# Alternate score units scaled by GpSimd and summed by accumulating DMAs, and the feed-forward weights quantised one piece per head

### Which function is being tuned?

```python
def attention(x, w_qkv, w_o):          # x is layernorm(input)
    ...
    scores = jnp.einsum('bqhd,bkhd->bhqk', q, k) / jnp.sqrt(jnp.float32(D_HEAD))
    probs = jax.nn.softmax(scores, axis=-1)
    values = jnp.einsum('bhqk,bhkd->bhkd', probs, v)   # sums probs over the queries q
    ...
def ffn(x, w1, b1, w2, b2):            # x is layernorm(x)
    def bit_quant(w):
        scale = jnp.maximum(jnp.mean(jnp.abs(w)), 1e-8)
        w_ternary = jnp.clip(jnp.round(w / scale), -1.0, 1.0)
        return w + jax.lax.stop_gradient(w_ternary - w)
    h = jax.nn.gelu(jnp.einsum('bsd,fd->bsf', x, bit_quant(w1)) + b1, approximate=False)
    return jnp.einsum('bsf,df->bsd', h, bit_quant(w2)) + b2
x = x + layernorm(attention(layernorm(x), w_qkv, w_o))
x = x + layernorm(ffn(layernorm(x), w1, b1, w2, b2))
```

### Which lines change?

Of the units, the even ones up to 12 are still scaled by ScalarE and added by GpSimd (into `pool_sum`). The odd ones up to 13 are scaled by GpSimd with a `tensor_scalar` of 128x2048, and from unit 3 on added into `dma_sum` by a DMA that accumulates in SBUF and that GpSimd issues. TensorE sums both tiles and units 14 and 15, so still four groups of rows a head; in the last head it sums units 8 to 15. There are seven buffers. Quantising takes place inside heads 1 to 14, 256 columns a head (768 in head 1), its results are stored to DRAM, and SyncE loads them back before the feed-forward network, w1 into `k_hi` and `k_lo`, w2 into `w2_hi` and `w2_lo`, which now lie where buffers 0 and 1 of `probs` are; the last head does not use these two buffers.

```diff
-    BUF = [0, 1, 2, 3, 4, 5, 0, 1, 2, 3, 4, 0, 1, 2, 3, 5]
-    BUFS = 6
-    SCALED = 13
-    SCALED_LAST = 9
+    BUFS = 7
+    BUF = [2, 3, 4, 5, 6, 0, 1, 2, 3, 4, 5, 6, 0, 1, 4, 5]
+    BUF_LAST = [2, 3, 4, 5, 6, 2, 3, 4, 5, 6, 2, 3, 4, 5, 6, 2]
+    BY_ACT = [0, 2, 4, 6, 8, 10, 12]
+    BY_DMA = [1, 3, 5, 7, 9, 11, 13]
+    BY_PE = [14, 15]
...
+            sp.wait_ge(s_ready, 2 * UNITS * LAST)
+            sp.dma_start(k_hi[:, 0, :].bitcast(F32), w_quantised[0][0]).then_inc(w1_loaded, 16)
+            sp.dma_start(k_lo[:, 0, :].bitcast(F32), w_quantised[0][1]).then_inc(w1_loaded, 16)
+            sp.wait_ge(c_added, LAST)
...
+            def quantise(m, first, width, stored, before):
...
+                pool.dma_start(w_quantised[m][:, :, bass.ds(first, width)].rearrange("l p n -> p l n"),
+                               quantised[:, :, 0:width].bitcast(F32)).then_inc(quantised_stored, 16)
...
+            def add_by_dma(h, u, buf):
+                i = BY_DMA.index(u)
+                scaled, added = SCALES * h + i + 1, 16 * (ADDS * h + i - 1)
+                if i > 1:
+                    wait_apart((pool_scaled, scaled), (dma_added, added))
+                else:
+                    wait_apart((pool_scaled, scaled))
+                pool.dma_start(dma_sum[:, :], probs[:, buf[u], :], accum_op=ALU.add).then_inc(dma_added, 16)
...
-                for u in range(1, SCALED_LAST if last else SCALED):
-                    add_scaled(h, u)
+                for u in BY_DMA_LAST if last else BY_DMA:
...
+                    pool.tensor_scalar(dma_sum[:, :] if u == BY_DMA[0] else probs[:, buf[u], :], probs[:, buf[u], :],
+                                       rinv[:, u % RING:u % RING + 1], 1.0, ALU.mult, ALU.mult).then_inc(pool_scaled, 1)
+                    if u != BY_DMA[0]:
+                        add_by_dma(h, u, buf)
+                        add_scaled(h, u - 1, buf)
+                    if u == 3 and not first:
                         pool.wait_ge(c_added, h)
                         split_value_output(h, par)
-                    if u == 8 and not (last_but_one or last):
+                    if u == 7 and quantises:
+                        quantises()
+                    if u == 9 and not (last_but_one or last):
                         pool.wait_ge(q_ready, 4 * h + 4)
                         split_query_key(h + 2, par)
...
-            pool.wait_ge(thresholds, 3)
-            pool.wait_ge(s_ready, 2 * UNITS * LAST)
-            for i in range(2 * FFN_PIECES):
-                quantise(i)
...
             def column_sums(h):
                 pe.wait_ge(exp_done, 2 * UNITS * (h + 1) + 2)
-                sum_scaled(h, sum_bank, True)
-                for u in BY_PE:
-                    ins = sum_unit(h, u, sum_bank, False, u == BY_PE[-1])
-                ins.then_inc(c_added, 1)
+                for u in BY_PE[:-1]:
+                    sum_unit(h, u, BUF, sum_bank, u == BY_PE[0])
+                sum_pool_adds(h, sum_bank, False)
+                sum_dma_adds(h, sum_bank, False)
+                sum_unit(h, BY_PE[-1], BUF, sum_bank, False, True).then_inc(c_added, 1)
```

More of the change, by code:

```diff
@@ L63, in sandwich_block @@
     FFN_PIECES = HC * DFF // BANK
-    PIECE_ORDER = list(range(2 * FFN_PIECES))
+    QP = BANK // 2
     CHUNK = 2 * P
@@ L72, in sandwich_block @@
     SUM_SLOT, TURN_SLOT = 1, 2
-    BUF = [0, 1, 2, 3, 4, 5, 0, 1, 2, 3, 4, 0, 1, 2, 3, 5]
-    BUFS = 6
-    SCALED = 13
-    SCALED_LAST = 9
-    ADDS = SCALED - 1
-    BY_PE = list(range(SCALED, UNITS))
-    BY_PE_LAST = list(range(SCALED_LAST, UNITS))
+    BUFS = 7
[4 more added lines that the diff above has]
+    BY_PE = [14, 15]
+    BY_ACT_LAST = [0, 2, 4, 6]
+    BY_DMA_LAST = [1, 3, 5, 7]
+    BY_PE_LAST = list(range(8, UNITS))
+    SCALES = len(BY_ACT)
+    ADDS = SCALES - 1
+    GROUPS = 2 + len(BY_PE)
     RING = 8
@@ L85, in sandwich_block, with before_in_buffer @@
     SUM_PAIR = (2 * SUM_SLOT + 2) % PAIRS
-    def before_in_buffer(r):
+    def before_in_buffer(r, last):
+        mine = BUF_LAST if last else BUF
         for d in range(1, UNITS + 1):
-            if BUF[(r - d) % UNITS] == BUF[r]:
-                return (r - d) % UNITS, r - d < 0
+            u = (r - d) % UNITS
+            if (mine if r >= d else BUF)[u] == mine[r]:
+                return u, r - d < 0
     with ExitStack() as ctx:
@@ L117, in sandwich_block @@
         wo_raw = sb("wo_raw", [P, HID])
+        with nc.sbuf_tensor("probs", [P, BUFS, TOKENS], F32) as probs, \
+                nc.sbuf_tensor("pool_sum", [P, TOKENS], F32) as pool_sum, \
+                nc.sbuf_tensor("dma_sum", [P, TOKENS], F32) as dma_sum:
+            pass
         w2_hi = sb("w2_hi", [P, FT, HID], F32R)
         w2_lo = sb("w2_lo", [P, FT, HID], F32R)
-        with nc.sbuf_tensor("probs", [P, BUFS, TOKENS], F32) as probs, \
-                nc.sbuf_tensor("weighted_sum", [P, TOKENS], F32) as weighted_sum:
-            pass
         hidden = sb("hidden", [P, 2, TOKENS])
@@ L127, in sandwich_block @@
         x_stage = sb("x_stage", [P, 2, BT, HID])
+        quantised = sb("quantised", [P, 2, BANK], F32R)
         c_row = sb("c_row", [P, BANK])
@@ L203, in sandwich_block @@
         c_added = sem("c_added")
-        weighted_read = sem("weighted_read")
-        probs_scaled = sem("probs_scaled")
-        weighted_added = sem("weighted_added")
+        pool_sum_read = sem("pool_sum_read")
+        dma_sum_read = sem("dma_sum_read")
+        act_scaled = sem("act_scaled")
+        pool_scaled = sem("pool_scaled")
+        pool_added = sem("pool_added")
+        dma_added = sem("dma_added")
         c_row_done = sem("c_row_done")
@@ L223, in sandwich_block @@
         quant_step = sem("quant_step")
-        piece_done = sem("piece_done")
+        w1_quantised = sem("w1_quantised")
+        w2_quantised = sem("w2_quantised")
+        quantised_stored = sem("quantised_stored")
+        w1_loaded = sem("w1_loaded")
+        w2_loaded = sem("w2_loaded")
         x_again = [sem(f"x_again{i}") for i in range(2)]
@@ L242, in sandwich_block @@
         w2_pieces = w2_in.rearrange("p (s f) d -> s p (f d)", f=BANK // HID)
+        w_columns = [w1_in.rearrange("p c f -> p (c f)"), w2_in.rearrange("p f d -> p (f d)")]
+        w_quantised = [nc.dram_tensor(f"w{m + 1}_quantised", (2, P, HC * DFF), F32, kind="Internal").ap()
+                       for m in range(2)]
         block = ctx.enter_context(nc.Block())
@@ L282, in _, with raw_weights @@
                 sp.dma_start(ffn_raw[:, i % 2, :], src).then_inc(piece_loaded[i % 2], 16)
-            with sp.Fori(2, HEADS) as h:
-                query_key_weights(h)
-                value_output_weights(h - 1)
-            value_output_weights(LAST)
[L289 to L293, removed]
+            def raw_weights(m, first, width, before):
+                need(sp, (w1_quantised, w2_quantised)[m], before)
+                sp.dma_start(ffn_raw[:, m, 0:width], w_columns[m][:, bass.ds(first, width)]).then_inc(piece_loaded[m], 16)
+            sp.wait_ge(abs_done, 2 * FFN_PIECES)
+            raw_weights(1, 0, BANK, 0)
+            raw_weights(0, 0, QP, 0)
+            with sp.Fori(1, HEADS // 2 - 1) as it:
+                query_key_weights(2 * it)
+                value_output_weights(2 * it - 1)
+                raw_weights(0, QP * it, QP, it)
+                query_key_weights(2 * it + 1)
+                value_output_weights(2 * it)
+                raw_weights(1, BANK - QP + QP * it, QP, it)
+            query_key_weights(LAST - 1)
+            value_output_weights(LAST - 2)
+            raw_weights(0, HC * DFF - QP, QP, HEADS // 2 - 1)
+            query_key_weights(LAST)
+            value_output_weights(LAST - 1)
+            value_output_weights(LAST)
+            sp.wait_ge(quantised_stored, 16 * (HEADS - 1))
+            sp.wait_ge(s_ready, 2 * UNITS * LAST)
+            sp.dma_start(k_hi[:, 0, :].bitcast(F32), w_quantised[0][0]).then_inc(w1_loaded, 16)
+            sp.dma_start(k_lo[:, 0, :].bitcast(F32), w_quantised[0][1]).then_inc(w1_loaded, 16)
+            sp.wait_ge(c_added, LAST)
+            sp.dma_start(w2_hi[:, :, :].bitcast(F32).rearrange("p f d -> p (f d)"), w_quantised[1][0]).then_inc(w2_loaded, 16)
+            sp.dma_start(w2_lo[:, :, :].bitcast(F32).rearrange("p f d -> p (f d)"), w_quantised[1][1]).then_inc(w2_loaded, 16)
             for b in range(XB):
                 if b == 0:
-                    sp.wait_ge(weighted_read, HEADS)
+                    sp.wait_ge(dma_sum_read, HEADS)
                 need(sp, tr_ready, 2 * b - 2)
@@ L343, in _ @@
             split_value_output(0, 0)
[L345 to L375, removed]
-                else:
-                    then(last)
@@ L379, in add_scaled, with wait_apart @@
[L379 to L385, removed]
-                for u in range(1, SCALED_LAST if last else SCALED):
-                    add_scaled(h, u)
-                    if u == 2 and not (isinstance(h, int) and h == 0):
```

(125 more changed lines are left out.)

### What did one profiled run look like?

How to read it: one execution, slowest core, us unless ns; L and a number is a source line. 1 busy time by engine, 2 the same in 40 slices (tenths; PEclk the granted TensorE clock), 3 DMA queues, 4 the chain that set the end, 5 groups by cost and what they waited for, 6 DMA issues and landing times.

```text
span 1459.3 us, 19811 instructions
## 1 busy us (share of the span) xinstructions
PE 1295.9 (89%) x6498; PEld 1004.1 (69%) x6498; DVE 1050.5 (72%) x2025; ACT 1125.3 (77%) x1534; POOL 1076.7 (74%) x385
## 2 busy tenths in 40 slices
PE   5779999999999999999999999999999999922997
PEld 4556777776767677776777676767677776612997
DVE  7776778786878777777777687768787777713863
ACT  3888979797979798888979797979798988601442
POOL 4594959595968779695959595959788685996543
PEclk9999999999999999999999999999999999975999
DMA  2100000000000000000000000000000000001001
GB/s 98 43 22 8 8 1 15 1 8 8 7 7 7 8 7 7 7 8 7 7 5 9 1 13 1 7 8 7 7 7 1 22 1 0 9 29 51 23 15 37
DMA packets 15972, 19.77 MB, mean 14 GB/s; under 512 B 1440, under 2 KB 11808, under 8 KB 15904
## 3 DMA queue, kind: packets, MB, share of 16 engines
q1 hardware_dynamic: 15904, 19.01, 4.1%
HBM read 16.91 MB, written 2.10 MB: 13 GB/s over the span
## 4 chain that ended last, share of the span: by engine, by line
PE 45%; ACT 21%; issue 13%; DVE 12%; POOL 8%; ACTq 0%; DMA 0%; POOLq 0%; DVEq 0%
PE ps_s L455 28%; PE ps_x L455 12%; ACT probs L731 9%; ACT probs L739 9%; DVE qmax L905 7%; PE ps_s L510 4%; POOL weighted_sum L382 3%; ACT v_hi L754 1%; ACT k_hi L701 1%; DVE negmax L909 1%; POOL tmp L366 1%; POOL tmp L367 1%; DVE stats L828 1%; PE ps_s L548 1%; POOL tmp L368 1%
## 5 line engine op out<-in xcount | busy, mean ns | idle before, releaser
L382 POOL TENSOR_TENSOR weighted_sum<-probs,weighted_sum 128x2048 f32<-128x2048 f32 x188 | 867.8, 4616 | 290.0 <-ACT probs L739 276.1
L905 DVE TENSOR_REDUCE qmax<-ps_s 128x1 f32<-128x1024 f32 x512 | 625.8, 1223 | 288.2 <-PE ps_s L455 276.7
L731 ACT ACTIVATE probs<-ps_s,negmax 128x1024 f32<-128x1024 f32 x512 | 567.0, 1118 | 163.4 <-DVE negmax L909 155.4
L455 PE MATMUL ps_s<-k_hi,q_hi 128*128 128x512 f32 x1024 | 422.5, 413 | 78.6 <-ACT probs L731 74.8
L455 PE MATMUL ps_s<-k_lo,q_hi 128*128 128x512 f32 x1024 | 401.6, 392 | 0.0
L455 PE MATMUL ps_s<-k_hi,q_lo 128*128 128x512 f32 x1024 | 401.4, 392 | 0.0
L739 ACT ACTIVATE probs<-probs,rinv 128x2048 f32<-128x2048 f32 x188 | 379.9, 2021 | 0.0
L455 PEld LDWEIGHTS ps_s<-k_hi,q_hi 128*128 128x128 f32 x1024 | 192.8, 188 | 199.2 <-ACT probs L731 134.4
L455 PEld LDWEIGHTS ps_s<-k_hi,q_lo 128*128 128x128 f32 x1024 | 192.9, 188 | 43.1
L455 PEld LDWEIGHTS ps_s<-k_lo,q_hi 128*128 128x128 f32 x1024 | 193.4, 189 | 32.0
L930 DVE SCALAR_TENSOR_TENSOR acc<-ps_x,c_col,acc 128x256 f32<-128x256 f32 x248 | 108.1, 478 | 1.4 <-PE ps_x L455 1.0
(11 more groups left out here) (125 smaller groups left out, 1691.9 us busy)
## 6 DMA issues: line engine op xcount, KB each, us to landing
wqk_raw<-in_w_qk SPq DMA_DIRECT2D x16, 256.0 KB, 2.6
ffn_raw<-in_w SPq DMA_DIRECT2D x16, 256.0 KB, 3.2
acc<-in_x SPq DMA_DIRECT2D x4, 512.0 KB, 5.7
wv_raw<-in_w_v SPq DMA_DIRECT2D x16, 128.0 KB, 2.0
wo_raw<-in_w_o SPq DMA_DIRECT2D x16, 128.0 KB, 2.0
x_stage<-in_x SPq DMA_DIRECT2D x4, 512.0 KB, 4.8
out<-acc SPq DMA_DIRECT2D x8, 256.0 KB, 2.1
b<-in_b SPq DMA_DIRECT2D x1, 128.0 KB, 6.6
```

Of the source, the lines that this page charges most:

```text
L382: pool.tensor_tensor(weighted_sum[:, :], probs[:, BUF[u], :], weighted_sum[:, :], ALU.add).then_inc(weighted_added, 1)
L455: ins = pe.matmul(ps, a, b, start=first and i == 0, stop=last and i == n - 1)
L731: act.activation(probs[:, BUF[r], j * PAIR:(j + 1) * PAIR], score_pair(r, j), ACT.Exp, bias=negmax[:, r % 2:r % 2 + 1], scale=1.0, accum_o ...
L905: dve.tensor_reduce(qmax[:, r % 2, j:j + 1], score_pair(r, j), AX_X, ALU.max).then_inc(qmax_done, 1)
```

### How long did it take before?

| | before |
|---|---|
| median of three runs | 1462.01 us |
| the profiled execution | 1461.09 us, span 1459.3 us |
| TensorE busy | 1295.9 us (89%) |
| VectorE busy | 1050.5 us (72%) |
| ScalarE busy | 1125.3 us (77%) |
| GpSimd busy | 1076.7 us (74%) |
| mean granted TensorE clock | 0.978 of full speed |
| one head, 584.28 to 662.68 us | 78.4 us: TensorE 73.78, VectorE 58.80, ScalarE 67.33, GpSimd 60.22 busy |
| the stretch 1289.5 to 1333.7 us | 44.2 us: GpSimd 41.46 busy, the other three 0.00 |

### What did the forecast say?

It took the `rstd` wait at the end of attention and a latency loop in middle heads as the bounds, with GpSimd becoming fullest: 1462 - 47 + 7 = 1422 us, between 1396 and 1470; faster 0.80.

### What happened to the run time?

New time over old: 1.007, so slower.

The changed kernel takes 1472.32 us (median of six runs, 1468.2 to 1474.64) against 1461.99 us before: a ratio of 1.007, 95% interval 1.0055 to 1.0085. It is slower by about 10 us. The profiled execution of the kernel after has a span of 1470.8 us against 1459.3.

What follows compares the result with a forecast made beforehand.

Steps and rivals of the forecast that it cites:

- the wait for `rstd` at the end of attention would go: End of attention: VectorE's 47.38 us wait nearly all goes, about 46 us, perhaps 1 us of slow clock behind it.
- the reload of the quantised weights would be hidden: After attention: reloading the quantised weights can start during the last head and should be hidden.
- a middle head runs at a latency loop of about 4.5 us a unit: Middle head: scores, maximum and the exponential freeing their ring place set the pace, about 4.5 us a unit.
- taking six scalings a head off ScalarE gives at most 1 us a head: Middle head: ScalarE loses six scalings but already waits in some units; 0.5 us a head expected, at most 1 us.
- a scaling by GpSimd costs 2.4 to 3 us: GpSimd in a head: each of seven scalings of 2048 elements takes 2.4 to 3 us, so 17 to 21 us.
- a head's piece of quantising costs 4.7 us: GpSimd in a head: quantising adds 4.7 us, giving 54 to 58 us of a head of 77.8.
- eight DMA issues: GpSimd in a head: eight DMA issues, which no row prices, have 20 us left for them.
- units 7 to 13 would run behind: Within a head: GpSimd's 17.24 us pause at the start stays, but units 7 to 13 then run behind.
- the column sums, which need the last accumulating DMA: End of a head: this wait is nothing or 3 us; net of ScalarE's gain 0.5 us a head.
- the 7 us that the sum had: Heads: net loss of 0.5 us a head, 7 us in 14 heads, added to the forecast.
- The way to the slower side that the prediction named: GpSimd: scaling at 6.3 us, some 88 us a head, 14 heads 10 us longer, about 1560 us; slower overall 0.17.

### Why was the prediction wrong?

The main cause of the measured 1472 us, 0.7% slower: the quantising that left the end of attention was put into GpSimd's work in front of units 9 and 10, whose buffers units 14 and 15 of the same head need. The heads grew by 61.7 us together (14.4 in head 1, 47.3 in heads 2 to 14), and that is more than the 45.5 us that the end gave. With the same quantising merely put behind unit 13, head 1 took 76.7 us instead of 91.6, no exponential waited, and the kernel took 1437 us instead of 1472; with nothing moved but a 2.7 us split of weights from behind unit 9 to behind unit 13, the kernel took 1429 us instead of 1472.

- That the wait for `rstd` at the end of attention would go, for 46 to 47 us: right. It fell from 47.38 to 0.57 us, and the stretch from the last column sums to the end by 45.5 us. With all quantising put back to the end that stretch is 39 us longer than with it behind unit 13.
- That the reload of the quantised weights would be hidden: right. From 1290 us on no engine of the changed kernel waits for a DMA.
- That a middle head runs at a latency loop of about 4.5 us a unit and that taking six scalings a head off ScalarE gives at most 1 us a head: right in its result. ScalarE's busy time in a head fell from 67.3 to 56.2 us, but with the last accumulating DMA of a head issued later heads 2 to 13 take 77.2 to 78.6 us, as before. Only the start up to head 0's column sums is shorter, by 5.9 us in the changed kernel.
- That a scaling by GpSimd costs 2.4 to 3 us: less, 2.08 us. That a head's piece of quantising costs 4.7 us: too small. It held GpSimd for 7.5 us, since an instruction of half the width takes more than half the time (a subtraction 0.74 us on 256 columns, 1.26 us on 512) and a store is issued behind it. The prediction left eight DMA issues unpriced; there are seven a head, 0.8 to 0.9 us each. GpSimd's busy time in head 6 is 57.8 us with them and about 53 without, where the prediction had 54 to 58 us without them. That GpSimd is not simply full is shown by its pause of 11 us at the next head's start.
- That units 7 to 13 would run behind, and that this would be felt at the column sums, which need the last accumulating DMA, for 0.5 us a head net: this is the step that failed. GpSimd ran behind as said, but the consumer that comes first is another: the exponential of unit 15 needs unit 10's buffer. There the loss was 3.6 us a head in heads 2 to 14, of which in head 6 about 2.5 us are the wait and 1.7 us the lower clock that TensorE was granted behind it (0.65 for 4.9 us). The column sums waited for the DMA in one head only, 3.3 us in head 14. Head 1, in which 768 columns are quantised in a row, was not worked out at all and cost 14.4 us. Together this is 61.7 us in the heads against the 7 us that the sum had, and it turned the sign.
- The way to the slower side that the prediction named, a scaling at 6.3 us and 88 us of GpSimd's time a head, did not occur. (Its own terms, 60.2 - 28 + 44 + 4.7, add up to 81 us, not 88, as long as the DMA issues have no price.) The kernel did become slower, but by a cause that the prediction had not listed.

A second cost stood behind the first. With quantising put behind unit 13, GpSimd is on time and issues the accumulating DMA of unit 13 about 2.3 us before VectorE's last work ahead of the jump back in the loop over heads. The DMA is then in flight when the engines jump, the first instruction packet comes 4 us late, and those heads took 83.5 to 84.9 us instead of 78.4. Leaving this DMA out, or issuing it about 4 us later, took that kernel from 1437 us down to 1410 and 1412. In the changed kernel a DMA is in flight at the jump too and VectorE's gap there is 4.0 us against 1.8 before, but it runs alongside the wait for GpSimd: the heads with the jump are no longer than the others (80.6 to 81.2 against 81.2 to 83.8 us for the even heads 2 to 12). So no part of the measured loss can be put down to it.

The Trainium skill, "Runtime: NRT & Kernel Launch", section "Instruction fetch mechanics", says that a taken branch out of the loaded pages forces a DMA fetch before execution goes on; the two packets on the instruction queue near each jump that was looked at agree with it. The Trainium skill, "DMA: Bandwidth & Descriptors", section "Queues, rings and completion order", says that a DMA engine takes turns between queues packet by packet. By that rule an instruction packet would wait for the packet ahead of it. At four jumps, two with quantising behind unit 13 and two with all of it at the end, the first packet came only when the 1 MB was through. At another, head 3 with quantising behind unit 13, the DMA had gone out only 1.0 us before VectorE's last work, and the packet came at 338.0 to 338.5 us in the middle of a transfer that lasted from 336.5 to about 341.5 us; VectorE's gap was 3.1 us and the head took 79.7 us. So how long an instruction packet waits depends on when it meets the transfer, and what decides it was not found.

### What carries over to other kernels?

Work that is moved from an exposed place into a busy engine's idle time must go where the idle time is. An engine that is idle for 17 us at one point of a head and busy at another has no room at the other. Ask for each buffer which slot takes it next and at what time the work that frees it ends, not only who reads the result last. And a large DMA in flight at a loop's jump can delay the engines behind it (VectorE by 3.7 us here), so look at what is in flight there when only every nth iteration is long.

### What did the runs show of the hardware?

- GpSimd's two-operation `tensor_scalar` with multiplications takes 2.08 us on 128x2048 float32 (1.0 ns an element of a row), while its comparison takes 1.57 us on 128x512 (3.1 ns) and its add of two tiles 4.6 to 4.9 us on 128x2048 (2.3 to 2.4 ns).
- A DMA that accumulates 1 MB from SBUF into SBUF lands 7.0 us after its issue (median; 8.2 to 8.4 us around a jump) and costs GpSimd 0.89 us, mostly 0.54 us after the scaling has ended. Six of them a head do not slow a head without a jump: the even heads 2 to 12 take 77.2 to 77.3 us with them when the last one is issued later, and 77.3 before the change.
- The first instruction packet near a loop's jump came 4 us late behind such a DMA, and VectorE's gap over the jump grew from 1.83 to 5.54 us. With the DMA issued 3.8, 2.3 and 1.0 us before VectorE's last work ahead of the jump the gap was 4.0, 5.5 and 3.1 us; with the DMA issued 1.5 to 1.8 us after it, 1.7 to 2.0 us.
- After TensorE had stood for 3.3 us its granted clock was 0.65 for 4.9 us (mostly the lower level), and after 4.6 us of standing 0.50 for at least 4.6 us. In both places the wait was paid a second time, with 1.7 and 2.3 us.
